# A graph layer with two mixture-of-experts levels: one expert's weighted sum in the middle stage goes from VectorE to TensorE

## The diff under test

In the middle stage ScalarE makes, for each block, a 128 x 128 matrix with the second expert's weights on its diagonal, in the buffer `xb` that held VectorE's intermediate sum. TensorE multiplies it with the second expert's rows, in fp32, and the correction accumulates onto that in PSUM. VectorE's first instruction of a block, and the drain behind it, go; its second one reads the sum from PSUM. TensorE now waits for the group's rows (`yab_loaded`) and for the diagonal.

```diff
@@ ScalarE
+            def weight_diag(c):
+                if c > 1:
+                    act.wait_ge(corr_made, c - 1)
+                act.activation(xb[:, c % 2, 0:P], ident[:, :], ACT.Copy, scale=p12[:, c, 1:2]).then_inc(weight_diag_made, 1)
+
             def group_mid(g, new, old):
                 G = g + NG
                 for b in range(GB):
+                    if g * GB + b == 0:
+                        weight_diag(0)
+                    if new and g * GB + b + 1 < NB:
+                        weight_diag(g * GB + b + 1)
                     q = G * GB + b
@@ VectorE
                         c = g * GB + b
                         dve.wait_ge(corr_made, c + 1)
-                        dve.scalar_tensor_tensor(xb[:, b % 2, :], yab[:, at(c, 1), 1, :], p12[:, at(c, 1), 1], Y[:, b % 2, :], ALU.mult, ALU.add)
-                        dve.drain()
-                        dve.scalar_tensor_tensor(xr[:, b, :], yab[:, at(c, 1), 0, :], p12[:, at(c, 1), 0], xb[:, b % 2, :],
+                        dve.scalar_tensor_tensor(xr[:, b, :], yab[:, at(c, 1), 0, :], p12[:, at(c, 1), 0], Y[:, b % 2, :],
                                                  ALU.mult, ALU.add).then_inc(xr_made, 1)
@@ TensorE
                         pe.wait_ge(xr_made, q - 1)
-                        pe.matmul(Y[:, b % 2, :], cT_all[CW * b:CW * (b + 1), g * P:(g + 1) * P], CB[CW * b:CW * (b + 1), :], start=True, stop=True).then_inc(corr_made, 1)
+                        pe.wait_ge(yab_loaded[g], 32)
+                        pe.wait_ge(weight_diag_made, g * GB + b + 1)
+                        pe.matmul(Y[:, b % 2, :], xb[:, b % 2, 0:P], yab[:, g * GB + b, 1, :], start=True, stop=False)
+                        pe.matmul(Y[:, b % 2, :], cT_all[CW * b:CW * (b + 1), g * P:(g + 1) * P], CB[CW * b:CW * (b + 1), :], start=False, stop=True).then_inc(corr_made, 1)
```

More of the change, by code:

```diff
@@ L268, in bass_gnn_moe @@
         corr_made = sem("corr_made")
+        weight_diag_made = sem("weight_diag_made")
         out_made = sem("out_made")
```

## What the kernel has to compute

```python
def _moe_level(x, Wr, W1, b1, W2, b2, k):
    probs = softmax(einsum('bsd,de->bse', x, Wr))
    _, top_idx = top_k(probs, k)
    dispatch = one_hot(top_idx, probs.shape[-1]).sum(axis=-2)
    xm = x[:, :, None, :] * dispatch[..., None]     # zero for the experts not chosen
    h = relu(einsum('bsed,edf->bsef', xm, W1) + b1)
    y = einsum('bsef,efd->bsed', h, W2) + b2
    return sum(y * probs[..., None], axis=2)        # over all experts

x = x + gnn(layernorm(x), adj, W, b)
h0 = _moe_level(layernorm(x), Wr0, W1_0, b1_0, W2_0, b2_0, 2)
out = x + _moe_level(h0, Wr1, W1_1, b1_1, W2_1, b2_1, 2)
```

## Where the time went without the edit

| | |
|---|---|
| median of 3 runs | 808.3 us (806.59 to 808.47) |
| the profiled execution: own time, span | 810.0 us, 808.2 us |
| mean granted TensorE clock | 0.894 of full speed |
| busy over the span: PE, PEld | 655.1 us (81%), 549.9 us (68%) |
| DVE, ACT, POOL | 479.6 us (59%), 416.4 us (52%), 268.8 us (33%) |

### One profiled run, no edit

One profiled execution on the slowest core, in us unless ns is written; L12 is line 12 of the kernel. 1 busy time (PEld: TensorE's weight loads), 2 busy tenths in 40 slices (PEclk: granted clock), 3 DMA queues, 4 the chain that ended last, 5 costly groups with the idle time before them and its releaser, 6 DMA issues. The chain is left out here.

```text
span 808.2 us, 19685 instructions
## 1 busy us (share of the span) xinstructions
PE 655.1 (81%) x5550; PEld 549.9 (68%) x5551; DVE 479.6 (59%) x1314; ACT 416.4 (52%) x724; POOL 268.8 (33%) x431
## 2 busy tenths in 40 slices
PE   5677599889519899999999588248889999999941
PEld 4555488778417788888888354227768888888830
DVE  4689845675683777786455378756634444444418
ACT  6789623343415888885544033358745544455500
POOL 4566323356561132332222116622122222222220
PEclk9899899889758999999999767568999999999985
DMA  8777152553534476532120512664132221211436
GB/s 280 218 245 241 41 164 80 144 183 107 162 112 123 107 152 157 156 105 54 46 46 27 189 61 92 204 183 131 30 54 47 53 49 46 52 47 44 144 121 219
DMA packets 97802, 95.30 MB, mean 118 GB/s; under 512 B 59137, under 2 KB 83394, under 8 KB 95490
## 3 DMA queue, kind: packets, MB, share of 16 engines
q1 hardware_dynamic: 87922, 71.25, 31.5%
q0 software_dynamic: 7392, 20.23, 7.1%
q10 hardware_dynamic: 2416, 2.91, 1.2%
HBM read 58.66 MB, written 27.31 MB: 106 GB/s over the span
## 5 line engine op out<-in xcount | busy, mean ns | idle before, releaser
L1106 ACT ACTIVATE U<-Z,tprm 128x256 f32<-128x256 f32 (+1 forms) x352 | 168.2, 529 | 163.9 <-PE Z L1521 106.3
L1519 PE MATMUL Z<-xT,R 128*128 128x256 f16 (+1 forms) x704 | 182.6, 263 | 12.9 <-issue 8.5
L1521 PE MATMUL Z<-xT,R 128*128 128x256 f16 (+1 forms) x704 | 182.7, 262 | 0.0
L1520 PE MATMUL Z<-xT,R 128*128 128x256 f16 (+1 forms) x704 | 181.7, 261 | 0.0
L1301 DVE TENSOR_TENSOR rows<-U 128x512 f16<-128x512 f32 (+1 forms) x176 | 108.9, 619 | 113.7 <-ACT U L1112 110.6
L988 POOL DMA_INDIRECT ys<-yout,yid x76 | 73.9, 973 | 306.4 <-DVE yout L1275 279.9
L1533 PE MATMUL Y<-R,U 128*128 x608 | 167.3, 275 | 2.5 <-DVE yout L1275 2.5
L1534 PE MATMUL Y<-R,U 128*128 x608 | 167.2, 275 | 0.0
L1535 PE MATMUL Y<-R,rows 128*128 x608 | 167.0, 275 | 0.0
L1519 PEld LDWEIGHTS Z<-xT,R 128*128 x704 | 70.8, 101 | 28.6 <-issue 19.0
L1438 PE MATMUL Y<-U,R 128*128 128x256 f16 x256 | 74.1, 289 | 3.8 <-DVE U L1217 3.8
(11 more groups left out here) (258 smaller groups left out, 1089.5 us busy)
## 6 DMA issues: line engine op xcount, KB each, us to landing
stage<-in_L_ffn_W_dram SPq DMA_DIRECT2D x24, 1024.0 KB
stage<-in_adj_dram SPq DMA_DIRECT2D x8, 1024.0 KB, 6.2
U<-in_adj_dram SPq DMA_DIRECT2D x8, 1024.0 KB, 5.4
R<-ys SPq DMA_DIRECT2D x16, 512.0 KB, 6.8
yout<-in_x_dram SPq DMA_DIRECT2D x18, 128.0 KB, 2.2
x_dram<-yout SPq DMA_DIRECT2D x16, 128.0 KB, 2.2
pad_rows<-zeros SPq DMA_DIRECT2D x8, 256.0 KB, 5.3
R<-x_dram SPq DMA_DIRECT2D x1, 2048.0 KB, 9.3
```

The source lines that it names most:

```text
L1106: act.activation(hid[:, c, 0:w], Z[:, c, 0:w], ACT.Relu, bias=tprm[:, h, 2 + c:3 + c], scale=tprm[:, h, 0:1]).then_inc(hid_made, 1)
L1519: pe.matmul(z, hi, xT[:, h, k, wide], start=(k == 0), stop=False)
L1520: pe.matmul(z, hi, xT[:, h, KD + k, wide], start=False, stop=False)
L1521: ins = pe.matmul(z, lo, xT[:, h, k, wide], start=False, stop=(k == KD - 1))
```

## A guess before measuring

TensorE was taken to bound the first group, VectorE the later ones until TensorE closes each at the lower clock. 6.8 + 0.8 - 1.1 = +6.5 us, lowered to +5.5 for the clock, gave 813.8 us, range 808 to 818.

## On the chip

Slower: a run takes 0.9% more time than it did.

| | before | after |
|---|---|---|
| median | 808.35 us (806.23 to 809.83, 6 runs) | 814.93 us (811.3 to 817.49, 6 runs) |
| ratio after : before | | 1.009, 95% interval 1.0075 to 1.0104 |
| the profiled execution: span | 808.2 us | 811.9 us |

By its median the kernel became 6.6 us slower (0.8%); the ratio in the table compares the means of the two sets of runs. The interval lies clear of 1, so the loss is real, though small. The first part of the page after (busy us, share of the span, instructions) shows what was moved: TensorE 10.5 us more, VectorE 7.9 us less, ScalarE 4.8 us more than in the table of before.

A forecast was written before the change was run, and what follows sets the result against it.

The forecast's parts named there:

- the first group costs about 6.8 us: Ahead of the first picks: six blocks' added products at 1.22 us, 7.3, less about 0.5 of slack: +6.8 us.
- early slack: First group of the middle stage: about 0.5 us deducted from the 7.3 us of six added products.
- the second expert's rows are about there when TensorE starts: Start of the middle stage: TensorE newly waits for these rows, but they have about arrived; no added cost counted.
- VectorE's saving is hidden in the first group: First group: TensorE bounds it, so VectorE's removed pass, some 0.56 us a block with drain, shortens nothing there.
- each repeated group changes by -0.7 to +1.9 us, say +0.4: Each of two repeated groups: two VectorE passes saved, two products added, in part on idle TensorE; +0.4 us taken.
- a mere possibility: Whole stage: a busier TensorE may hold or regain the high clock for a while; a point lower, +6.5 to +5.5.
- -1.1 for VectorE: Each of the two repeated groups: the picks' chain saves two VectorE passes, -1.1 us.
- +1.4 to +2.4 for two products: Each repeated group: two products return between last transposes and logits, 2 x 0.69 to 2 x 1.22 us.
- the last group saves 1.1 us: Last group of the middle stage: a change of -1.1 us.
- The sum: Middle stage: 6.8 + 0.8 - 1.1 = +6.5 us, lowered to +5.5 for the clock.
- The strongest way to the other side: First group: full-height matmuls raise the clock, blocks shrink from 2.4 to about 2.1 us; about 804.5 us; faster 0.12.
- ScalarE's diagonals: Middle stage: making the diagonal fits into ScalarE's idle time, 4.46 us busy of 15.00.

## Afterwards

### Why the prediction was right in its sum, and where its steps missed

The kernel went from 808.35 to 814.93 us, ratio of the means 1.009; the forecast was 813.8 us. The main cause is TensorE's added fp32 products in the first group of the middle stage, where TensorE alone is the limit and its clock is at the low level: in the changed kernel it is busy 18.55 of 18.55 us there, at a granted clock of 0.50. With the product taken back in the first four of the 16 blocks alone, the kernel took 808.85 us beside 809.85 us of the kernel before on the same chip (ratio of the means 0.9997, interval 0.9975 to 1.002).

- **That the first group costs about 6.8 us** came out as 7.20 us, but its two parts were off against each other, so that the small miss of the sum is luck. It was put as six products of 1.22 us, less 0.5 us of early slack. A product lengthens a block by 1.05 us only (2.11 us for the two of the second group that lie ahead of the first picks; the first group's four cost 4.15 us, a mean of 1.04 over unequal parts): the records of a product last 1.20 us, but the next matmul starts 1.13 us after it, and the block went from 2.42 to 3.48 us.
- **That the second expert's rows are about there when TensorE starts** was wrong. In place of 0.5 us of slack there was a wait: TensorE stood 1.43 us until the rows' DMA landed, and its first matmul for a block came 3.85 us into the stage instead of 1.94. With the first group's product put back to VectorE and all new waits kept, the first picks started 0.94 us later than with the waits gone as well. 6 x 1.05 + 0.94 is 7.2.
- **That VectorE's saving is hidden in the first group** held: VectorE works 4.58 of 18.55 us there. (The stretch of 15.00 us that was read for it before the change also took in the twelve dummy matmuls, from 471.60 us on; up to there TensorE had no gap either, at 0.50.) A pass that runs while its engine waits for another is worth nothing.
- **That each repeated group changes by -0.7 to +1.9 us, say +0.4,** missed for the first of them: the intervals between picks changed by -1.31 and +0.04 us. In the shorter one the clock stayed at 1.00 up to the next group's dummy matmuls (8.80 us with a mean of 1.00), where the kernel before ended its group at 0.50; in the other one it fell to 0.51 for the last 5.50 us. The forecast had taken this as a mere possibility and deducted one microsecond for it. It had left VectorE as the limit of these groups until their end; with the products TensorE was busy 12.09 of the 12.09 us (before 11.12 of 13.40) and VectorE 9.30 (before 11.19), so that TensorE's clock set the length. In four such intervals with the same work they took 11.73 us at a mean clock of 0.92, 12.09 at 0.89, 13.49 at 0.78 and 14.59 at 0.72; the first and the last are from the run with extra dummy matmuls ahead of and in the first group. The stated bounds do not come out of the forecast's own terms either: -1.1 for VectorE and +1.4 to +2.4 for two products give +0.3 to +1.3, and less only as far as the products fall on idle time.
- **That the last group saves 1.1 us** came out as 0.88.
- **The sum.** Forecast for the stage: 6.8 + 0.8 - 1.1 = 6.5, less one for the clock. Measured up to the last picks: 7.20 - 1.31 + 0.04 - 0.88 = 5.05 us. The median rose by 6.6, near the forecast 5.5, and that closeness is in part luck. The rest was not traced to a cause: ahead of the stage, where the four kernels without extra dummies do the same work but for ScalarE's first diagonals, their profiled executions differ by 3.2 us (the stage begins at 452.90 to 456.14); behind the stage, six profiled executions of this study (both kernels, and the experiments) differ by 2.5 us (276.4 to 278.9 us from the next stage's dummy matmuls to the end).
- **The strongest way to the other side,** that the added full-height matmuls raise the clock in the first group, did not happen: it was 0.50 through all of it.
- **ScalarE's diagonals** (0.39 us each, 16 of them) fitted into its idle time, as forecast: all new waits of the first group together cost the 0.94 us named above.

The Trainium skill, "TensorE: Matmul & The Clock Gate", section "What's actually happening", says that the clock is throttled by default and that activity releases it. The dummy fp16 matmuls agree: in the changed kernel the clock rose during them at 478.5 us. The fp32 work ahead of them does not: by the records TensorE was busy without a break for 18.55 us and stayed at 0.50. Here the measurement decides.

### What to carry to other kernels

Price a move between engines by the stretch, not by the stage's mean: the same change cost 7.2 us up to the first group's picks, where the receiving engine was the limit, and gave 2.15 us back in the rest of the stage. Where the receiving engine is TensorE, take the price from a row at the clock that this stretch is granted, since the same product held TensorE for 1.13 us at 1.2 GHz and for 0.61 us at 2.4 GHz. A move can also make the receiving engine the limit in stretches where it was not: here the later groups then followed TensorE's clock. A new operand in an in-order queue also moves the wait for that operand forward: look when its DMA lands, not when the old reader used it.

### What was not expected of the hardware

A stream of fp32 matmuls did not raise the granted clock: 18.55 us of TensorE busy by the records, all at 0.50; it rose during the dense fp16 dummy matmuls that follow. The same fp32 work kept a clock that was already high up to the next dummies in one group, and lost it in the next, so that groups with the same work took 12.09 and 13.49 us, and 14.59 and 11.73 us in the run with extra dummies. What decides between the two was not settled.
